# Second layer: the mask products of a slot's scores set directly behind the scores, ahead of the products for row maxima

## The chip, the cores and the metric

The kernel runs on one core of one Trainium2 chip. The metric is the device time of one execution in microseconds (us); the median of the runs shown counts.

## The reference, cut to what matters

Two layers work on `x` of 8 x 512 x 128. Each adds `mixer(xn) * silu(ffn(xn))` to its input, with `xn` the normalised input. The change lies in the second layer, in the attention that is a part of its feed-forward branch:

```python
q = concat([q_nope, rope(q_rope)]); k = concat([kv, rope(k_rope)])      # 16 heads, 512 rows per batch
att = einsum('bhqd,bhkd->bhqk', q, k) / sqrt(64)
att = where(tril(ones((t, t))), att, -inf)
att = softmax(att, axis=-1)
y = einsum('bhqk,bhkd->bhqd', att, v)
```

The rest of that layer (a second causal attention with one head, experts with a router, norms) and a scan that belongs to the first layer are computed beside it.

## The kernel before, in words

The second layer is written as one list of 24 slots per batch entry, 192 slots for 8 entries. Each engine walks through the same slots in order and takes what is due in each; the other work is tied to slots by a table of numbers. Heads go in quads of four and a quad takes six slots. In a slot TensorE does four things for the attention above:

- `scores(slot)` writes keys by queries for two heads into `bank[1]`, turned, so that the softmax's exponential can be taken over whole rows. It has to wait (`p_ready`) until ScalarE has read the slot before out of the same bank. Rows of the operands are 49 (32 turned, 16 latent and one that carries the row maximum), so the two heads stand at partitions 0 and 64 and their products run side by side in the two halves of the array.
- `maxima(quad, j)` writes queries by keys of a quad that is eight slots (`LEAD`) ahead into `bank[0]`. VectorE takes the row maxima from there (`reduce_maxima`), and they enter the scores later as the 49th row. It waits (`max_used`) until VectorE has read the slot before out of that bank. It uses 48 rows and the same two halves.
- `mask_scores(slot)` adds the causal mask to `bank[1]`, by bf16 products of the identity with a table of -1e30, over all 128 rows of the array. The last of them tells ScalarE (`st_psum`) that the exponential may start.
- `mask_maxima(j)` does the same for `bank[0]`; its last one tells VectorE (`max_psum`).

In every second slot `weigh` then multiplies probabilities by values, with four products side by side in 32 columns of the array each. After that comes the slot's other work: projections, expert products, transposes, most of it over the whole array. The three forms (two halves of 64 rows; the whole array; four strips of 32 columns) are seen in the profile's shapes as 48 or 49 rows, 128\*128 and 128\*32.

`bank[0]` and `bank[1]` each exist once, so a slot's scores, its exponential and the next slot's scores follow each other, and so do the maxima, their reduction and the next maxima. ScalarE begins each slot with the exponential and VectorE with the reduction; behind these stands the slot's other work, in order.

In the first eight slots with maxima (slots -8 to -1) there are no scores, and in the last eight with scores there are no maxima; both stand in the 184 slots between.

Of the kernel before, what the change touches and what calls it, by code (L numbers as in the profile page):

```python
# [1022 lines left out]
def layer1(nc, sems_of_stage, bk, bank, c, x, ys, out, t):  # L1023
# [5 lines left out]
    with ExitStack() as own:  # L1029
# [112 lines left out]
        QUADS, SLOT0, SLOT1 = 4 * B, -SLOTS - 6, SLOTS * B + SLOTS + 2  # L1142

        with nc.Block() as block:
# [90 lines left out]
            def _(pe):  # L1235
# [12 lines left out]
                def keep_clock(to, n):  # L1248

                    for _ in range(n):  # L1250
                        mm(to[:, 0:L], t["ident16"][:], t["mask16"][:].unsqueeze(1).to_broadcast([P, J, P]), start=True, stop=True)

                def scores(slot):
                    quad, r = divmod(slot, 6)
                    kg, pr = divmod(r, 2)
                    b, pair = quad // 4, 2 * (quad % 2) + pr
                    if r == 0:
                        pe.wait_ge(max_in[quad % 2], 16 * (quad // 2 + 1))
                        if quad % 4 == 0:
                            pe.wait_ge(s["kk_ready"], b + 1)  # L1260
                    if slot >= 1:
                        pe.wait_ge(s["p_ready"], slot)
                    for kt, at in key_groups[kg]:
                        n = L - kt * P
                        for par in range(2):
                            rows = slice(64 * par, 64 * par + KD)
                            mm(bank[1][:, par, at:at + n], kk[rows, b % 2, kt * P:(kt + 1) * P],  # L1267
                               q_all[rows, quad // 2 % 3, pair, kt * P:L].bitcast(F32), start=(at == 0), stop=False)

                def masked(to, table, starts):  # L1270

                    if len(starts) == 1:
                        return mm(to[:, starts[0]:starts[0] + P], t["ident16"][:], table[:], start=False, stop=True)  # L1273
                    first, second = (at // P for at in starts)
                    return mm(to.rearrange("p (a w) -> p a w", w=P)[:, first:second + 1:second - first, :], t["ident16"][:],  # L1275
                              table[:].unsqueeze(1).to_broadcast([P, 2, P]), start=False, stop=True)

                def mask_scores(slot):
                    kg = slot % 6 // 2
                    for par in range(2):  # L1280
                        last = masked(bank[1][:, par, :], t["mask_t16"], [at for _, at in key_groups[kg]])
                    last.then_inc(s["st_psum"], 1)
# [18 lines left out]
                def maxima(quad, j):  # L1301
                    pr, g = divmod(j, KG)
                    b, pair = quad // 4, 2 * (quad % 2) + pr
                    if quad == 0 and j < 2:
                        keep_clock(bk(3), 6 if j == 0 else 8)
                    if j == 0 and quad % 2 == 0:
                        pe.wait_ge(q_in[quad % 4 // 2], 96 * (b + 1))
                        pe.wait_ge(s["kr_ready"], b + 1)
                    if 6 * quad + j >= 1:
                        pe.wait_ge(s["max_used"], 6 * quad + j)  # L1310
                    for i, at in query_groups[g]:
                        n = (i + 1) * P
                        for par in range(2):
                            rows = slice(64 * par, 64 * par + KQ)
                            mm(bank[0][:, par, at:at + n], q_all[rows, quad // 2 % 3, pair, i * P:(i + 1) * P], kr[rows, b % 2, 0:n],  # L1315
                               start=(at == 0), stop=False)

                def mask_maxima(j):
                    for par in range(2):
                        last = masked(bank[0][:, par, :], t["mask16"], [at + i * P for i, at in query_groups[j % KG]])  # L1320
                    last.then_inc(s["max_psum"], 1)
# [104 lines left out]
                for slot in range(SLOT0, SLOT1):  # L1426
                    quad, j = divmod(slot + LEAD, 6)
                    if 0 <= slot < SLOTS * B:
                        scores(slot)
                    if 0 <= quad < QUADS:  # L1430
                        maxima(quad, j)
                    if 0 <= slot < SLOTS * B:
                        mask_scores(slot)
                    if 0 <= quad < QUADS:
                        mask_maxima(j)
                    if slot % 2 == 0 and 2 <= slot <= SLOTS * B:
                        quad, kg = divmod(slot // 2 - 1, KG)
# [686 lines left out]
```

## Time and profile before

| | |
|---|---|
| median of 3 runs | 1188.8 us (1187.99 to 1196.42) |
| the profiled execution | 1191.11 us, of which the span from first to last instruction is 1189.3 us |
| TensorE (PE) busy | 1043.3 us, 88% of the span |
| VectorE (DVE) busy | 934.4 us, 79% |
| ScalarE (ACT) busy | 652.7 us, 55% |
| GpSimd (POOL) busy | 302.5 us, 25% |
| granted TensorE clock, mean | 0.946 |

The slots with scores run from about 397 us to 1150 us. The ends of matmuls in this profile are modelled, so a record of a matmul is longer than the time that it keeps the engine: the step from one matmul's start to the next one's says more. An idle time in square brackets stands before the instruction in whose row it is, with what ended it.

### The profile page before, as it was taken

The page shows a single profiled execution, that of the slowest core. Times are in us where ns is not written, and L with a number is a line of the kernel's source. Part 1 is how long each engine was busy: PE and PEld are TensorE (multiplying, and loading weights), DVE is VectorE, ACT ScalarE, POOL GpSimd, SP SyncE. Part 2 cuts the span into 40 slices and gives each one's busy share as a digit, 9 for nine tenths or more (in the row PEclk, how much of TensorE's full clock was granted, in tenths as well). Part 3 has the DMA queues.
Part 4 walks back from the last instruction along what each step waited for, and adds up shares of the span by engine and source line. Part 5 has one row for each costly group of instructions (what it writes and reads, how often), then busy time and mean ns, then how long its engine had stood idle before and what let it go on. Part 6 is the DMA issues. An engine that isn't in the chain of part 4 may idle for free.

```text
span 1189.3 us, 19164 instructions
## 1 busy us (share of the span) xinstructions
PE 1043.3 (88%) x6725; PEld 665.6 (56%) x6725; DVE 934.4 (79%) x1428; ACT 652.7 (55%) x1218; POOL 302.5 (25%) x371
## 2 busy tenths in 40 slices
PE   6669999999977887889899988998989999999887
PEld 6457877878833443454464454555446446446454
DVE  6857888888648878689889989889998998665525
ACT  3647667757322553466635656557654664563632
POOL 2056454555040420320212042042022130100000
PEclk9669999999978778899999999899998999999999
DMA  6758767778236316325424542543633451130020
GB/s 178 223 183 255 220 213 239 230 232 241 80 113 137 112 66 134 98 84 135 119 88 107 143 129 80 106 126 122 127 115 100 125 126 38 37 73 29 15 52 18
DMA packets 96908, 150.16 MB, mean 126 GB/s; under 512 B 26824, under 2 KB 55824, under 8 KB 96752
## 3 DMA queue, kind: packets, MB, share of 16 engines
q1 hardware_dynamic: 73680, 72.26, 23.4%
q0 software_dynamic: 22976, 76.43, 21.3%
q8 instruction: 55, 0.90, 0.3%
q10 hardware_dynamic: 160, 0.26, 0.1%
q14 instruction: 37, 0.30, 0.1%
HBM read 124.27 MB, written 11.54 MB: 114 GB/s over the span
## 4 chain that ended last, share of the span: by engine, by line
PE 32%; DVE 22%; issue 8%; ACT 7%; DMA 2%; POOL 1%; SPq 0%; DVEq 0%; ACTq 0%; POOLq 0%
PE bank L1267 8%; DVE neg_max L1815 4%; ACT probs L1589 3%; DVE sc_state L299 3%; PE bank L1357 3%; PE bank L1296 2%; PE bank L1315 2%; PE bank L1352 2%; DVE sc_y L316 2%; PE bank L1273 2%; DVE sc_ub L292 2%; PE bank L1275 1%; PE bank L1348 1%; PE bank L1540 1%; ACT q_kind L1631 1%
## 5 line engine op out<-in xcount | busy, mean ns | idle before, releaser
L1589 ACT ACTIVATE probs<-bank 128x1024 f32<-128x1024 f32 (+1 forms) x192 | 168.9, 880 | 221.2 <-PE bank L1273 151.8
L1815 DVE TENSOR_REDUCE neg_max<-bank 128x2 f32<-128x1024 f32 (+3 forms) x256 | 202.3, 811 | 96.7 <-PE bank L1273 60.5
L1267 PE MATMUL bank<-q_all,kk 49*128 49x512 f32 (+3 forms) x1024 | 196.4, 482 | 33.3 <-ACT probs L1589 26.0
L213 POOL DMA_DIRECT2D sc_bc_wide<-scan_bc x128 | 73.0, 572 | 405.7 <-DVE sc_ub L292 196.1
L1267 PEld LDWEIGHTS bank<-q_all,kk 49*128 49x128 f32 x1024 | 84.6, 189 | 131.8 <-ACT probs L1589 58.1
L796 PE MATMUL bank<-xcol,wst 128*128 128x256 f32 x624 | 149.6, 383 | 0.6 <-ACT xcol L858 0.6
L299 DVE TENSOR_TENSOR_SCAN sc_state<-sc_a,sc_ub 128x1024 f32<-128x1024 f32 x64 | 145.8, 2279 | 0.0
L917 POOL DMA_INDIRECT xrow<-sorted_in,token_of x78 | 103.3, 1324 | 118.5 <-PE bank L783 63.3
L1315 PE MATMUL bank<-kr,q_all 48*128 48x512 f32 (+3 forms) x512 | 112.0, 473 | 21.9 <-DVE neg_max L1815 20.9
L796 PEld LDWEIGHTS bank<-xcol,wst 128*128 128x128 f32 x624 | 114.1, 193 | 13.5 <-issue 0.9
L942 DVE SCALAR_TENSOR_TENSOR hid<-bank,wst,gel 128x256 f32<-128x256 f32 x156 | 67.3, 473 | 37.3 <-issue 24.0
L1296 PE MATMUL bank<-probs,vaug 128*32 128x512 f32 (+3 forms) x1024 | 93.1, 460 | 0.0
L292 DVE TENSOR_TENSOR sc_ub<-sc_u,sc_bc_wide 128x1024 f32<-128x1024 f32 x64 | 78.0, 1219 | 16.1 <-DMA sc_bc_wide<-scan_bc 14.2
L1769 POOL DMA_INDIRECT expert_out<-sorted_out,slot x64 | 75.9, 1187 | 54.2 <-POOLq L139 35.1
L251 ACT ACTIVATE sc_a<-sc_dt,neg_a 128x511 f32<-128x511 f32 x128 | 84.2, 711 | 6.0 <-PEq L699 4.6
L812 PE MATMUL bank<-w,hid 128*128 x624 | 84.9, 279 | 0.5 <-DVE hid L942 0.5
L812 PEld LDWEIGHTS bank<-w,hid 128*128 128x128 f32 x624 | 77.1, 191 | 11.6 <-issue 7.6
L1315 PEld LDWEIGHTS bank<-kr,q_all 48*128 48x128 f32 x512 | 48.1, 196 | 56.7 <-DVE neg_max L1815 38.8
L871 ACT ACTIVATE gel<-bank,wst 128x256 f32<-128x256 f32 x156 | 64.6, 477 | 22.9 <-PE bank L796 22.3
L309 DVE TENSOR_TENSOR sc_ub<-sc_state,sc_bc_wide 128x1024 f32<-128x1024 f32 x56 | 67.9, 1213 | 0.0
L316 DVE TENSOR_TENSOR sc_y<-sc_y,sc_ub 128x1024 f32<-128x1024 f32 x56 | 67.9, 1213 | 0.0
L1273 PEld LDWEIGHTS bank<-mask_t,ident 128*128 128x128 bf16 x256 | 14.7, 98 | 46.4 <-issue 42.0
(324 smaller groups left out, 1744.3 us busy)
## 6 DMA issues: line engine op xcount, KB each, us to landing
sc_bc_wide<-scan_bc POOLq DMA_DIRECT2D x128, 512.0 KB, 5.0
wst<-in_wexp SPq DMA_DIRECT2D x39, 512.0 KB, 3.8
rec_wide<-head_recips SPq DMA_DIRECT2D x31, 256.0 KB
p_t<-gates_turned SPq DMA_DIRECT2D x14, 512.0 KB, 6.5
q_all<-p_t SPq DMA_DIRECT2D x48, 128.0 KB, 4.5
q_all<-q_kind SPq DMA_DIRECT2D x46, 128.0 KB, 4.2
sorted_out<-xrow SPq DMA_DIRECT2D x7, 640.0 KB, 6.3
rows_all<-in_x SPq DMA_DIRECT2D x8, 256.0 KB, 5.0
```

What stands on the lines that cost most here:

```text
L251: last = self.nc.scalar.activation(self.v["a"][:, n % 2, j, 1:L], self.v["dt"][:, 1:L], ACT.Exp, scale=self.neg_a[:, state:state + 1])
L292: self.nc.vector.tensor_tensor(v["ub"][:], v["u"][:].unsqueeze(1).to_broadcast([P, PER, L]), v["bc_wide"][:, n % 2, 0, :, :], ALU.mult).th ...
L299: self.nc.vector.tensor_tensor_scan(merged(v["state"][:]), merged(v["a"][:, n % 2, :, :]), merged(v["ub"][:]), 0.0, ALU.mult, ALU.add).the ...
L316: self.nc.vector.tensor_tensor(v["y"][:], v["y"][:], v["ub"][:], ALU.add).then_inc(s["sc_add"], 1)
L796: last = mm(bk(inner(m)[half])[:, i * ROWS:(i + 1) * ROWS], wst[:, w % WB, half * FF + f * P:half * FF + (f + 1) * P], xcol[:, w % 3, :], ...
L812: last = mm(bk(5)[:, r * P:(r + 1) * P], hid[:, m % 4, i, r * P:(r + 1) * P], w2[:, bass.ds(e * FF + f * P, P)], start=False, stop=(f == F ...
L917: nc.gpsimd.indirect_dma_start(out=xrow[:, m, :], out_offset=None, in_=xs[0:B * L], in_offset=bass.IndirectOffsetOnAxis(ap=t["token_of"][: ...
L1267: mm(bank[1][:, par, at:at + n], kk[rows, b % 2, kt * P:(kt + 1) * P], q_all[rows, quad // 2 % 3, pair, kt * P:L].bitcast(F32), start=(at ...
L1296: last = mm(bk(4)[row:row + 32, kt * P:L], vaug[:, b % 2, kt, :], probs[:, (6 * quad + 2 * kg + pr) % RING, par, at:at + L - kt * P], star ...
L1315: mm(bank[0][:, par, at:at + n], q_all[rows, quad // 2 % 3, pair, i * P:(i + 1) * P], kr[rows, b % 2, 0:n], start=(at == 0), stop=False)
L1589: af(probs[:, slot % RING, :, 0:width], bank[1][:, :, 0:width], ACT.Exp, scale=0.125).then_inc(s["p_ready"], 1)
L1815: last = v.tensor_reduce(neg_max[:, quad % 2, pr:4:2, i], bank[0][:, :, at:at + (i + 1) * P], AX, ALU.max, negate=True)
```

## The change

For a slot that has both, the order of the four steps was scores, maxima, mask of scores, mask of maxima. It becomes scores, mask of scores, maxima, mask of maxima. With the maxima their waits move too: for VectorE's reduction of the slot before, and, at the start of every second quad, for that quad's query rows and for the keys. Nothing is added or removed.

```diff
@@ -1427,11 +1427,10 @@
                     quad, j = divmod(slot + LEAD, 6)
                     if 0 <= slot < SLOTS * B:
                         scores(slot)
-                    if 0 <= quad < QUADS:
-                        maxima(quad, j)
                     if 0 <= slot < SLOTS * B:
                         mask_scores(slot)
                     if 0 <= quad < QUADS:
+                        maxima(quad, j)
                         mask_maxima(j)
                     if slot % 2 == 0 and 2 <= slot <= SLOTS * B:
                         quad, kg = divmod(slot // 2 - 1, KG)
```

On TensorE, three slots in the middle of the second layer (L1267 scores, L1315 maxima, `mask_t` the mask of scores, `mask` that of maxima, L1296 the product with the values) stood like this before:

```order
L1267 MATMUL bank<-q_all,kk 128x512 x2
L1315 MATMUL bank<-kr,q_all 128x512 x2
L1273 MATMUL bank<-mask_t,ident 128x128 x2
L1273 MATMUL bank<-mask,ident 128x128 x2
L1559 MATMUL bank<-v,p_t 128x128 x10
L1267 MATMUL bank<-q_all,kk 128x384 x2
L1267 MATMUL bank<-q_all,kk 128x128 x2
L1315 MATMUL bank<-kr,q_all 128x384 x2
L1315 MATMUL bank<-kr,q_all 128x128 x2
L1275 MATMUL bank<-mask_t,ident 128x2x128 x2
L1275 MATMUL bank<-mask,ident 128x256 x2
L1296 MATMUL bank<-probs,vaug 32x512 x4
```

The same place now:

```order
L1267 MATMUL bank<-q_all,kk 128x512 x2
L1273 MATMUL bank<-mask_t,ident 128x128 x2
L1315 MATMUL bank<-kr,q_all 128x512 x2
L1273 MATMUL bank<-mask,ident 128x128 x2
L1558 MATMUL bank<-v,p_t 128x128 x10
L1267 MATMUL bank<-q_all,kk 128x384 x2
L1267 MATMUL bank<-q_all,kk 128x128 x2
L1275 MATMUL bank<-mask_t,ident 128x2x128 x2
L1315 MATMUL bank<-kr,q_all 128x384 x2
L1315 MATMUL bank<-kr,q_all 128x128 x2
L1275 MATMUL bank<-mask,ident 128x256 x2
L1296 MATMUL bank<-probs,vaug 32x512 x4
```

The two mask products of the scores moved up over the maxima, so products in halves of the array and products over the whole array now alternate twice in a slot instead of once; scores, maxima and all other work keep their sequence.

The second place is the same engine some slots later, with the waits (the names in brackets are those of an earlier stage that used the same semaphores: `r_decay_ready` is here `p_ready`, `r_weights_psum` is `max_used`). Before:

```order
L1267 MATMUL bank<-q_all,kk 128x256 [waits r_decay_ready]
L1267 MATMUL bank<-q_all,kk 128x256
L1315 MATMUL bank<-kr,q_all 128x512 [waits r_weights_psum]
L1315 MATMUL bank<-kr,q_all 128x512
L1273 MATMUL bank<-mask_t,ident 128x128 x2
L1273 MATMUL bank<-mask,ident 128x128 x2
L1296 MATMUL bank<-probs,vaug 32x384 [waits r_decay_ready]
```

Now:

```order
L1267 MATMUL bank<-q_all,kk 128x256 [waits r_decay_ready]
L1267 MATMUL bank<-q_all,kk 128x256
L1273 MATMUL bank<-mask_t,ident 128x128 x2
L1315 MATMUL bank<-kr,q_all 128x512 [waits r_weights_psum]
L1315 MATMUL bank<-kr,q_all 128x512
L1273 MATMUL bank<-mask,ident 128x128 x2
L1296 MATMUL bank<-probs,vaug 32x384 [waits r_decay_ready]
```

The wait for VectorE's reduction stands behind the mask products of the scores instead of ahead of them. On ScalarE, VectorE, GpSimd and the DMA queue of SyncE nothing changes its place.

## Rows read from the trace of the kernel before

**Rows 1.** Busy time by stretch: stretch, length, engines, granted clock, DMA share, GB/s.

```profile
560.00:780.00 220.00, 197.38 (x1342) 111.67 (x1338) 195.25 (x279) 132.49 (x233) 45.87 (x59) 0.97 0.42 112
780.00:1002.00 222.00, 206.00 (x1459) 118.18 (x1455) 203.85 (x284) 130.78 (x239) 54.42 (x63) 0.98 0.43 111
1002.00:1150.00 148.00, 137.04 (x1009) 76.90 (x1009) 83.44 (x146) 78.33 (x136) 6.01 (x11) 1.00 0.18 44
```

**Rows 2.** Waits from 397 to 1150 us: total, times, longest; the last from 1127 us.

```profile
PE bank L1267 <- ACT probs L1589: 26.0, 41, 2.7
PE bank L1315 <- DVE neg_max L1815: 16.0, 22, 2.4
DVE neg_max L1815 <- PE bank L1273: 55.7, 35, 4.1
DVE neg_max L1815 <- PE bank L1275: 35.9, 24, 5.8
...
PE bank L1267 <- ACT probs L1589: 3.4, 4, 1.1
```

**Rows 3.** Chain that ended last: start, length, engine and line; ten of its pieces.

```profile
399.50 0.21 PE bank L1315 x2
403.22 0.43 PE bank L1315 x2
407.87 0.24 PE bank L1315 x4
464.76 0.80 PE bank L1315 x2
1005.18 0.50 PE bank L1315 x2
1030.30 0.50 PE bank L1315 x4
1118.12 0.24 PE bank L1315 x2
...
1118.62 1.03 ACT probs L1589
...
1126.44 0.12 PE bank L1315 x2
```

**Rows 4.** Timeline of PE: start, length of the group, line, shape, count.

```profile
803.26 0.28 PE L1273 MATMUL bank<-mask,ident 128*128 128x128 bf16 x2
803.37 2.45 PE L1559 MATMUL bank<-v,p_t 128*128 128x128 f32 x20
...
1052.77 0.28 PE L1326 MATMUL bank<-c_ident,neg_max 128*16 128x128 f32 x1
1052.88 2.74 PE L1352 MATMUL bank<-work_b,c_wu 128*128 128x512 f32 x6
...
1093.02 0.28 PE L1273 MATMUL bank<-mask,ident 128*128 128x128 bf16 x2
1093.22 1.07 PE L1296 MATMUL bank<-probs,vaug 128*32 128x384 f32 x16
1094.22 0.28 PE L1326 MATMUL bank<-c_ident,neg_max 128*16 128x128 f32 x1
1094.43 0.70 PE L1267 MATMUL bank<-q_all,kk 49*128 49x256 f32 x4
...
1095.14 0.23 PE L1315 MATMUL bank<-kr,q_all 48*128 48x128 f32 x2
1095.31 0.23 PE L1273 MATMUL bank<-mask_t,ident 128*128 128x128 bf16 x1
```

**Rows 5.** Timeline of PE and DVE in a slot in which DVE is late.

```profile
838.32 0.27 PE L1273 MATMUL bank<-mask,ident 128*128 128x128 bf16 x2
...
839.85 1.21 DVE L1815 TENSOR_REDUCE neg_max<-bank 128x2 f32<-128x1024 f32 x1
...
841.11 0.50 PE L1315 MATMUL bank<-kr,q_all 48*128 48x384 f32 x4 [0.68 <-DVE neg_max L1815]
```

## Prediction

> **What bounds the kernel now.** I read the busy time by stretch first. From 560 to 1002 us TensorE and VectorE are both nearly full: 197.38 and 195.25 us of 220, then 206.00 and 203.85 of 222 [rows 1]. From 1002 to 1150 us, where the scan has ended, VectorE falls to 83.44 of 148 us and TensorE stays at 137.04. The granted clock is 0.97 to 1.00, so slow matmuls are not the matter. Since both engines are full, the list of waits has to tell which one leads when. VectorE's reduction waited for TensorE's masks 35 + 24 = 59 times, for 55.7 + 35.9 us [rows 2]: in these slots TensorE led. TensorE waited for the exponential 41 times (26.0 us, 0.63 us on average; four of these, 3.4 us, lie behind the last maxima, where the change does nothing) and for the reduction 22 times (16.0 us).
>
> The chain that ended last gives the same picture slot by slot. It passes through the maxima (L1315) in 90 of the 184 slots that the change touches. In 47 it stays on TensorE behind the masks (the first at 403.22, the last at 1126.44), in 11 it goes from the masks to VectorE's reduction (407.87 to 1005.18), in 28 from the mask of the scores to the exponential (399.50 to 1118.12), as with the exponential at 1118.62, and in 4 it comes from the reduction into the maxima (464.76 to 1030.30) [rows 3]. 19 of the 28 exponentials lead straight back to the next slot's scores, 9 to other work of ScalarE. In the other 94 slots something else leads, mostly VectorE.
>
> **The change part by part.** *What it saves.* The exponential's start no longer waits for the maxima. On the chain the maxima lengthen the way from scores to mask by 0.12 us (256 columns, 1126.44) and 0.24 (the other two shapes, 407.87 and 1118.12) at full clock [rows 3], 0.20 on average. TensorE then does them under the exponential, where it waited 0.63 us on average. What goes under it is 0.20 us and the price below, 0.19, together 0.39: that fits into the mean wait but not into the shorter ones. I take 0.17 us for each of 28 slots: 4.8 us. Where the chain enters the maxima from VectorE, the masks of the scores are already done when the reduction ends, which saves these products, 0.11 us for two of 128 columns (803.26 to 803.37, [rows 4]) and twice that for 256: 4 slots by 0.15, 0.6 us.
>
> *What it costs.* No instruction is added, but products in halves of the array (scores, maxima) and over the whole array (masks) now alternate once more, and each change of form shows a gap. Two mask products followed by a product over the whole array take 0.11 us from start to start (803.26 to 803.37); the same two followed by products in 32 columns take 0.20 (1093.02 to 1093.22). One transpose followed by a product over the whole array takes 0.11 (1052.77 to 1052.88), followed by the scores, in halves, 0.21 (1094.22 to 1094.43). The other way, maxima in halves and then a mask: 0.17 from the first of two side by side (1095.14 to 1095.31), where 128 columns of one product take 0.055 and the second starts 0.01 later [rows 4]. So a change of form costs about 0.095 us in every direction. Before, a slot paid for it between maxima and masks; now it pays between scores and mask, mask and maxima, maxima and mask: two more, 0.19 us. Where TensorE leads, nothing covers it: 47 + 11 slots by 0.19 are 11.0 us.
>
> The Trainium skill, page TensorEngine Tiling (Array Packing), section Key Properties, states that a change of tiling mode, not of the tile alone, drains TensorE, and so speaks against this change. The steps above agree with it, at 0.095 us a time; the sum goes by them.
>
> *The 94 other slots.* There the price lies under VectorE's work. At 838.32 the masks of the maxima start; the reduction comes only at 839.85, some 1.3 us after they are done, and TensorE then waits 0.68 us for it at 841.11 [rows 5]. The cover is VectorE's other work in the slot. The bounds are nothing and 94 by 0.19, 17.9 us; such a slot being near to the lower end, I take 0.02 us each, 1.9 us, for those with little room.
>
> *What else moves.* The wait for the reduction stands ahead of the maxima as before, and what is queued behind it is now one thing less, since the mask of the scores is out. VectorE gets its maxima 0.19 us later in a slot, which is in the 11 and the 94 above. No DMA and no other queue is passed.
>
> The sum: 11.0 + 1.9 - 4.8 - 0.6 = +7.5 us. From the profiled execution's 1191.1 us that is 1198.6; it lies 2.3 above the median of 1188.8, so for the median I say **1196 us**.
>
> **The rivals.**
>
> *TensorE pays in nearly every slot (slower).* TensorE and VectorE can be one slot apart at most, since each bank of scores and maxima exists once. If VectorE's slack is used up by lag that adds up over several slots (0.19 each against 0.68 after a few of them [rows 5]), half to all of the 94 slots pay too: 8.9 to 17.9 us instead of 1.9, together +14.5 to +23.5, 1203 to 1212 us. For it: TensorE is at 93% of the stretch from 780 us. Against it: in that slot alone there are 1.3 us between the masks and the reduction. It decides from some 35 of the 94 slots on.
>
> *A change of form costs a whole drain (slower).* A lone transpose of 128 columns has a record of 0.28 us while the step is 0.11 [rows 4]: 0.17 us would be its way through the array. Priced so, 58 slots by 0.34 are 19.7 us, +16.2 in all, 1205 us. Against it: three rows show 0.09 to 0.10. The Trainium skill, page TensorE: Matmul & The Clock Gate, section Single matmul latency, gives (398 + N)/2.4 ns for a lone warm matmul; less its step, that is an estimate of 163 ns for the drain, with which the sum would come to +15.4 us.
>
> *The change of form is hidden (no change).* If the array's gap falls into time in which TensorE is held anyway, the savings stand alone: -5.4 us, 1183. For it: a wait follows the second change in the slots with a late reduction. Against it: 58 slots have no such wait.
>
> *The waits go away (faster).* If the earlier exponential lets ScalarE run ahead, TensorE may lose most of the 22.6 us of waits for it in slots with maxima and of the 16.0 for the reduction. With no price that would be up to -38 us, with the price in 58 slots -28: 1151 to 1161; with half of it, 1175. Against it: ScalarE is busy for some 60% of the first two stretches [rows 1] and is off the chain in most slots.
>
> **How the numbers follow.** Chances: the forecast 0.52 (+2 to +11 us), TensorE pays in nearly every slot 0.25, whole drain 0.05, hidden 0.12, waits go away 0.06. One per cent, 11.9 us, is about what a measurement of this kernel can tell from no change. Faster by over 1% holds the last case alone, 0.06 or a little more, 0.07. Within 1%: forecast and hidden, 0.63. Slower by over 1%: the two slower cases, 0.30. The range leaves out the last case and the upper half of the first rival: 1179 to 1209 us.
>
> **What would show it.** In the changed kernel's trace the step from the last mask of the scores to the maxima should be 0.15 us where TensorE does not wait (0.055 and 0.095), and that from the last maxima product to their mask about as now. A slot in which TensorE leads should be 0.19 us longer. TensorE's waits for the exponential should fall from 26.0 us to about 12, and VectorE's waits for the masks of the maxima rise from 91.6 us by 5 to 12. The prediction is wrong if the step is as short as between scores and maxima before, if the waits for the exponential stay, or if VectorE waits in many more than 59 slots, which would be the first rival.

## The result, and the profile after

The changed kernel is slower: 1212.66 us against 1191.69, four executions of each in turn on one chip, a ratio of 1.016 [1.0094, 1.0227]. Timed again beside the experiments it was 1208.28 against 1192.15, 1.0136 [1.0095, 1.0177], that is 16 us more (11 to 21). The forecast of 1196 was too low: the first median lies above the range of 1179 to 1209, the repeat just inside its upper end, and the loss is twice the 7.5 us forecast. The direction was right, and changes of form are what costs, but the price of a slot was set too low. The profiled execution took 1214.82 us with a span of 1213.0. Two slow executions are left out of the comparisons below, one of split (1235.42 us) and one of the halves in the new order (1242.47).

The stretches of [rows 1] in the changed kernel (columns as there):

```profile
560.00:780.00 220.00, 204.85 (x1296) 107.75 (x1296) 191.10 (x276) 130.56 (x227) 45.77 (x57) 0.97 0.42 110
780.00:1002.00 222.00, 213.96 (x1415) 112.02 (x1409) 200.69 (x280) 131.55 (x240) 55.06 (x65) 0.99 0.43 114
1002.00:1150.00 148.00, 145.37 (x1009) 77.70 (x1011) 90.46 (x154) 76.34 (x134) 5.66 (x10) 1.00 0.16 38
```

TensorE is 7 to 8 us busier in each stretch, at the same clock, and has 15, 8 and 3 us to spare where it had 23, 16 and 11. VectorE does less per stretch in the first two: it is now held up. The shares that the page of the profile gives for the chain that ended last say the same:

```profile
PE 40%; DVE 19%; issue 6%; ACT 5%; DMA 1%; POOL 1%; SPq 0%; DVEq 0%; ACTq 0%; POOLq 0%
```

Before, TensorE had 32% of it, VectorE 22% and ScalarE 7%. The chain passes through the maxima in 102 slots instead of 90; counted over all slots with scores it stays on TensorE in 87 instead of 50 and leads to the exponential in 9 instead of 33.

The waits that answer to [rows 2], from 390 to 1180 us because the program ends later:

```profile
DVE neg_max L1814 <- PE bank L1273: 64.7, 47, 4.6
DVE neg_max L1814 <- PE bank L1275: 41.8, 27, 7.2
PE bank L1267 <- ACT probs L1588: 13.6, 24, 2.4
...
PE bank L1315 <- DVE neg_max L1814: 8.0, 11, 3.2
```

TensorE's waits for the exponential and for the reduction have halved, as the change lets one expect. VectorE's for the masks of the maxima rose from 93.7 us (61 times, read over the same 390 to 1180 us, which takes in two waits ahead of the 397 us of [rows 2]) to 106.5 (74 times). So TensorE waits 20 us less and the kernel is still longer: TensorE itself has become longer.

Where, a single slot shows. This is TensorE's timeline in the changed kernel (start, length of the group, shape, count), in a slot with scores in 256 columns and maxima in 512 that is followed by the product with the values:

```profile
1109.74 0.70 PE L1267 MATMUL bank<-q_all,kk 49*128 49x256 f32 x4 [0.58 <-ACT probs L1588]
1110.38 0.28 PE L1273 MATMUL bank<-mask_t,ident 128*128 128x128 bf16 x2
1110.59 0.50 PE L1315 MATMUL bank<-kr,q_all 48*128 48x512 f32 x2
1111.03 0.28 PE L1273 MATMUL bank<-mask,ident 128*128 128x128 bf16 x2
1111.24 1.07 PE L1296 MATMUL bank<-probs,vaug 128*32 128x384 f32 x16
```

And the same kind of slot in the kernel before, the one whose end is in [rows 4]:

```profile
1092.03 0.70 PE L1267 MATMUL bank<-q_all,kk 49*128 49x256 f32 x4 [1.00 <-ACT probs L1589]
1092.38 0.58 PE L1315 MATMUL bank<-kr,q_all 48*128 48x512 f32 x2
1092.90 0.28 PE L1273 MATMUL bank<-mask_t,ident 128*128 128x128 bf16 x2
```

From the scores to the product with the values it is 1.50 us now (1109.74 to 1111.24), and was 1.19 (1092.03 to 1093.22). The step that I had named, from the last mask to the maxima, is as forecast: 0.21 for two masks of 0.055 and the change. The step behind the maxima is longer than its parts: 0.43 us (1110.59 to 1111.03), where 512 columns stream in 0.21 and the change takes 0.10. Some 0.12 is left over. (Before, the starts were 0.52 apart, 1092.38 to 1092.90, but there the record of the maxima begins some 0.18 before the last pass of the scores has streamed.)

The weight loads of the same two slots tell what it is (PEld, columns as above). Before:

```profile
1092.03 0.30 PEld L1267 LDWEIGHTS bank<-q_all,kk 49*128 49x128 f32 x4 [1.18 <-ACT probs L1589]
1092.36 0.19 PEld L1315 LDWEIGHTS bank<-kr,q_all 48*128 48x128 f32 x2
```

After:

```profile
1109.74 0.30 PEld L1267 LDWEIGHTS bank<-q_all,kk 49*128 49x128 f32 x4 [0.76 <-ACT probs L1588]
1110.37 0.11 PEld L1273 LDWEIGHTS bank<-mask_t,ident 128*128 128x128 bf16 x2 [0.33 <-issue]
1110.59 0.19 PEld L1315 LDWEIGHTS bank<-kr,q_all 48*128 48x128 f32 x2
```

Before, the weights of the maxima were loaded at 1092.36, while the last pass of the scores, in the same form, still streamed. Now the load begins at 1110.59 with its own product, behind the change of form, and nothing covers it.

Over all slots of a kind, taken where no wait falls into the slot (17 to 30 of each kind in each kernel), the medians from the scores to what follows the slot are, in ns (384 stands for products of 384 and of 128 columns, and their mask products have 256 columns; the others have 128):

```
columns of scores/maxima, what follows   before   changed  split  halves, old order  halves, new order
256/384, product over the whole array      1214      1513   1515               1219               1270
256/512, product with the values           1198      1500   1500               1104               1164
384/256, product over the whole array      1529      1830   1831               1534               1537
384/384, product with the values           1846      2148   2147               1757               1758
512/256, product with the values           1505      1812   1808               1419               1474
512/512, product over the whole array      1532      1832   1834               1536               1590
```

It is 0.30 us in all six kinds, whatever the columns, where I had put 0.19. The three columns on the right belong to the experiments.

### The profile page after: what moved, and what is told of

Its sections match the earlier page's. It is cut to its first block, busy times and chain, and to the rows that moved or that the text cites. A ratio compares the mean times of both kernels' runs of the same rounds, so it can differ in the third digit from the quotient of the medians.

```text
span 1213.0 us, 19164 instructions
## 1 busy us (share of the span) xinstructions
PE 1096.4 (90%) x6725; PEld 665.3 (55%) x6725; DVE 935.5 (77%) x1428; ACT 654.5 (54%) x1218; POOL 300.9 (25%) x371
## 4 chain that ended last, share of the span: by engine, by line
PE 40%; DVE 19%; issue 6%; ACT 5%; DMA 1%; POOL 1%; SPq 0%; DVEq 0%; ACTq 0%; POOLq 0%
PE bank L1267 9%; PE bank L1296 4%; PE bank L1315 4%; DVE sc_state L299 3%; DVE neg_max L1814 3%; PE bank L1357 3%; PE bank L1273 3%; PE bank L1348 2%; PE bank L1352 2%; PE bank L1275 2%; ACT probs L1588 1%; DVE sc_ub L292 1%; PE bank L1338 1%; DVE sc_ub L309 1%; DVE sc_y L316 1%
## 5 line engine op out<-in xcount | busy, mean ns | idle before, releaser
L1267 PE MATMUL bank<-q_all,kk 49*128 49x512 f32 (+3 forms) x1024 | 200.0, 489 | 16.7 <-ACT probs L1588 13.6
L1267 PEld LDWEIGHTS bank<-q_all,kk 49*128 49x128 f32 x1024 | 86.0, 193 | 116.0 <-ACT probs L1588 45.4
L1315 PE MATMUL bank<-kr,q_all 48*128 48x512 f32 (+3 forms) x512 | 92.1, 397 | 13.5 <-DVE neg_max L1814 11.5
L1296 PE MATMUL bank<-probs,vaug 128*32 128x512 f32 (+3 forms) x1024 | 93.2, 460 | 0.0
L1315 PEld LDWEIGHTS bank<-kr,q_all 48*128 48x128 f32 x512 | 44.6, 190 | 44.9 <-issue 18.2
```

The lines of the kernel that those rows point to most:

```text
L1296: last = mm(bk(4)[row:row + 32, kt * P:L], vaug[:, b % 2, kt, :], probs[:, (6 * quad + 2 * kg + pr) % RING, par, at:at + L - kt * P], star ...
```

## The experiments

Two explanations stood against each other. A: TensorE's own slot has become longer by 0.30 us, two changes of form and a weight load that can no longer be made ahead. C: the order itself costs, because the maxima come later or the moved waits hold up other work; then it must stay when the price of the forms is taken away. B, in some expectations, stands between them: 0.19 us for the forms, and the rest as in C.

**The changed kernel again.** No edit.

> The changed kernel once more, timed in more rounds, since its loss is near to what a measurement can tell. Both theories expect what was measured at first, 1.2 to 2.0% over the kernel before. If it comes out within 1%, the forecast stood and there is little to explain.

1208.28 us, 1.0136 [1.0095, 1.0177]. Its waits repeat the first profile: 13.6 us in 24 waits for the exponential, 104.0 in 71 of VectorE for the masks. The slowdown is real, and 16 us is the number to explain.

**The price without the earlier exponential (split).** The first mask product of the scores goes ahead of the maxima, the second stays behind them: as many changes of form as in the changed kernel, but the exponential starts no earlier than before.

```diff
+                def mask_scores(slot, par):
+                    last = masked(bank[1][:, par, :], t["mask_t16"], [at for _, at in key_groups[kg]])
+                    if par == 1:
+                        last.then_inc(s["st_psum"], 1)
...
                         scores(slot)
+                        mask_scores(slot, 0)
                     if 0 <= quad < QUADS:
                         maxima(quad, j)
                     if 0 <= slot < SLOTS * B:
-                        mask_scores(slot)
+                        mask_scores(slot, 1)
```

> The order of before, but of the two mask products of the scores the first goes ahead of the maxima, the second stays behind them. The exponential starts where it did, the maxima are masked where they were, no wait is moved; only the form of the array changes two more times in a slot. Theory A (two more changes of form and a weight load that nothing covers cost about 0.3 us in a slot in which TensorE leads, and some 5 us came back from the earlier exponential): as slow as the changed kernel or some us slower, +18 to +27 us. Theory B (the form change costs the 0.19 us that I took, and the rest of the loss comes from the maxima and VectorE's reduction being late): +8 to +13 us. Theory C (the loss comes from the moved waits and the later maxima alone): within 3 us of before.

1224.35 us, 1.0262 [1.022, 1.0305]: 31 us more than before (26 to 36) and 15 more than the changed kernel, at or above the upper end of theory A's 18 to 27 and far from B and C. TensorE's timeline in a slot with 256 and 384 columns:

```profile
1120.05 0.70 PE L1267 MATMUL bank<-q_all,kk 49*128 49x256 f32 x4
1120.69 0.23 PE L1273 MATMUL bank<-mask_t,ident 128*128 128x128 bf16 x1
1120.85 0.50 PE L1315 MATMUL bank<-kr,q_all 48*128 48x384 f32 x4
1121.28 0.23 PE L1273 MATMUL bank<-mask_t,ident 128*128 128x128 bf16 x1
1121.35 0.38 PE L1275 MATMUL bank<-mask,ident 128*128 128x256 bf16 x2
1121.57 2.84 PE L1362 MATMUL bank<-wvo,o 128*128 128x128 f32 x24
```

1.52 us, where it was 1.21: the price in the slot is that of the changed kernel, with another order. One mask product to the maxima takes 0.16 (1120.69 to 1120.85), the maxima to the next mask again 0.43. TensorE still waits for the exponential:

```profile
PE bank L1267 <- ACT probs L1590: 24.1, 39, 2.4
```

So the price doesn't hang on which mask stands ahead, and the earlier exponential does pay something back: in the sum's own terms the 28 exponential slots now pay 0.30 instead of saving 0.17 and the 4 others 0.30 instead of saving 0.15, together 15 us, and 15 were measured. The two parts of it can't be told apart in this run.

**The price taken away (halves, old and new order).** Each mask product over 128 rows becomes two over 64, so that it has the form of scores and maxima. The identity and both masks are needed with their halves exchanged for that: six small copies on VectorE at the start of the layer (the expectation counts more). The first kernel keeps the order of before, the second has the changed order.

```diff
+                    rows = slice(64 * par, 64 * par + 64)
+                    ident_of, mask_of = (t["ident16"][rows, :], table[rows, :]) if half == 0 else (turned16[rows, 0, :], swapped[rows, :])
...
-                    for par in range(2):
-                        last = masked(bank[1][:, par, :], t["mask_t16"], [at for _, at in key_groups[kg]])
+                    for half in range(2):
+                        for par in range(2):
+                            last = masked(bank[1][:, par, :], t["mask_t16"], turned16[:, 2, :], [at for _, at in key_groups[kg]], par, half)
```

> The order of before, but the masks are added in the same form as scores and maxima: in each half of the array two products of 64 rows, one after the other, instead of one of 128. Nothing changes form inside a slot. Twelve small copies at the start of the layer (six on VectorE) lay the tables out for it. Theory A: the change between maxima and masks goes, the one behind the masks stays where a full product or the product with the values follows; where the next scores or the product with the values follow directly one change or more is saved, 0.1 to 0.3 us in some 30 slots led by TensorE: 3 to 9 us faster than before. Theory C: no difference from before.

> The changed order (mask of the scores directly behind the scores, then maxima and their mask) with the masks in halves as in the run beside it, so that the order is changed and the form is not. Theory A: the price is gone and the savings of the earlier exponential stand, 3 to 8 us faster than the order of before with masks in halves, 6 to 15 us faster than before. Theory B: some loss stays, +5 to +10 us against the order of before with masks in halves. Theory C: the whole loss stays, some +20 us against it.

1192.69 us in the old order, 0.9997 [0.9976, 1.0018], and 1191.75 in the new, 0.9992 [0.9966, 1.0019]. With one form from scores to masks the changed order costs nothing that the time shows. The gains that both expectations named, 3 to 9 us and 6 to 15 us against before, did not come. TensorE in the new order, the kind of slot shown first, with the weight load of its maxima:

```profile
1093.61 0.70 PE L1268 MATMUL bank<-q_all,kk 49*128 49x256 f32 x4 [0.86 <-ACT probs L1595]
1094.14 0.23 PE L1276 MATMUL bank<-mask_t,ident 64*128 64x128 bf16 x2
1094.20 0.22 PE L1276 MATMUL bank<-turned 64*128 64x128 bf16 x2
1094.23 0.48 PE L1319 MATMUL bank<-kr,q_all 48*128 48x512 f32 x2
1094.55 0.23 PE L1276 MATMUL bank<-mask,ident 64*128 64x128 bf16 x2
1094.62 0.22 PE L1276 MATMUL bank<-turned 64*128 64x128 bf16 x2
1094.77 1.07 PE L1300 MATMUL bank<-probs,vaug 128*32 128x384 f32 x16
...
1094.20 0.19 PEld L1319 LDWEIGHTS bank<-kr,q_all 48*128 48x128 f32 x2
```

And in the old order:

```profile
1095.52 0.70 PE L1268 MATMUL bank<-q_all,kk 49*128 49x256 f32 x4 [1.01 <-ACT probs L1596]
1095.87 0.58 PE L1319 MATMUL bank<-kr,q_all 48*128 48x512 f32 x2
1096.29 0.23 PE L1276 MATMUL bank<-mask_t,ident 64*128 64x128 bf16 x2
```

The same sequence with the masks in halves, 1.16 us instead of 1.50. This is what speaks against C: the waits and the late maxima are the same, and the 16 us are gone.

The 0.03 us from the last mask to the maxima does not mean that the load is free again. It starts with the last masks (1094.20), and these stream for only 0.055 us. From the scores to the masks behind the maxima it is 0.94 us in the new order (1093.61 to 1094.55), 0.83 without the score masks' own 0.11, and 0.77 in the old (1095.52 to 1096.29), where the scores cover the load: 0.06 is left open. The table says the same: the new order has 0.05 to 0.06 us more in the four kinds of slot whose score masks have 128 columns, and nothing more in the two with 256, whose 0.107 us cover the whole load.

The time doesn't show the saving, though: new against old order is -0.6 us with the interval from -4 to +3, where my sum had -5.4, or some -3 with that uncovered load in two thirds of the 58 slots. TensorE's waits for the exponential fell only from 24.6 us in 38 waits to 20.2 in 35. Nor does the 0.09 us that the halves save in slots followed by the values show in the time; if a half of the 47 chain slots are of that kind it is 2 us, less than the interval.

**The change in even slots, and in odd slots.** Half of the change each, to see where the price falls and whether it adds up.

```diff
+                    early = slot % 2 == 0
                     if 0 <= slot < SLOTS * B:
                         scores(slot)
+                        if early:
+                            mask_scores(slot)
                     if 0 <= quad < QUADS:
                         maxima(quad, j)
-                    if 0 <= slot < SLOTS * B:
+                    if 0 <= slot < SLOTS * B and not early:
                         mask_scores(slot)
```

(and `slot % 2 == 1` in the other)

> The change in every second slot only: in even slots (behind whose masks the product with the values follows) the mask of the scores goes ahead of the maxima, in odd ones the order is that of before. Theory A (each slot pays for two more changes of form and an open weight load where TensorE leads): TensorE leads in most even slots, since the product with the values lies under the exponential, so more than half of the loss, +9 to +14 us. If the loss sat in a few places of the layer, it would not divide between even and odd.

> The change in odd slots only. Theory A: here TensorE often waits for the exponential, which then starts some 0.2 us earlier and covers part of the price: +2 to +7 us; even and odd together about the loss of the whole change, 16 us.

Even 1195.89, 1.0033 [1.0018, 1.0048], 4 us; odd 1204.04, 1.0101 [1.0073, 1.013], 12 us. Together 16, the whole change: within the intervals the price adds up slot by slot, as expected. Which half has more of it came out the other way round from what I expected. TensorE's waits in the two, even first:

```profile
PE bank L1267 <- ACT probs L1592: 20.8, 31, 2.7
PE bank L1315 <- DVE neg_max L1818: 10.9, 21, 2.1
```

```profile
PE bank L1267 <- ACT probs L1592: 18.2, 31, 2.4
PE bank L1315 <- DVE neg_max L1818: 18.0, 28, 3.2
```

In the even kernel TensorE waits 7 us less for the reduction than in the odd one, and 3 us more for the exponential. That is 4 us, about as much as lies between the two profiled executions (1200.62 and 1204.15), but half of the 8 between the medians; why the even slots can pay more of the price out of waits is not settled.

**The other pair exchanged (mask_swap).** The mask of the maxima goes ahead of the mask of the scores, all else as before. No change of form is added; VectorE's reduction is free earlier, the exponential later.

```diff
                         maxima(quad, j)
+                        mask_maxima(j)
                     if 0 <= slot < SLOTS * B:
                         mask_scores(slot)
-                    if 0 <= quad < QUADS:
-                        mask_maxima(j)
```

> The order of before, but the masks of the maxima ahead of those of the scores: the exponential starts 0.11 to 0.22 us later, the reduction as much earlier, and no form changes more often. It tells what the start of the exponential is worth. By the prediction's saving (0.17 us in 28 slots for a start 0.20 us earlier) a start 0.15 us later costs some 4 us, and the earlier reduction gives back up to 2: +1 to +5 us. If the exponential's start is worth little: within 1 us.

1197.54 us, 1.005 [1.0021, 1.0078]: 6 us more (2.5 to 9), though the slots are as long as before (1198 ns in the second row of the table). TensorE waits more for the exponential:

```profile
PE bank L1267 <- ACT probs L1588: 30.2, 47, 2.7
```

The exponential starts later by the mask of the maxima, 0.11 or 0.22 us, and 28 slots by 0.17 would be 4.8 us. But the 6 us are the mean of two groups: five of the ten executions took 1191.7 to 1194.4 us and five 1200.6 to 1204.1. The profiled one, 1191.96, is of the first group and as fast as before, although TensorE waits 4 us more in it. So this run agrees with the size of my saving term without showing it; what parts the two groups stays open.

**The change of form by itself (forms).** Test products into a bank that is idle at that time, in a slot where TensorE has time to spare; nothing uses their results. One execution, read from its trace.

```diff
+                    for _ in range(4):
+                        whole()
+                        halves(t["ident16"][:], t["mask16"][:])
...
+                    for _ in range(4):
+                        whole()
+                        halves(ident[:], ident[:])
```

> The kernel before with test products where TensorE is idle for some 4 us, ahead of the third slot with maxima; their results are used by nothing. Single products over the whole array alternate with pairs in halves, first with bf16, then with fp32 weights. From start to start, by theory A: from a product over the whole array to a pair 0.15 us (0.055 and 0.095); from a pair with bf16 weights to the next product over the whole array 0.17 to 0.20; from a pair with fp32 weights 0.30 (0.107 for two passes, 0.095, and 0.10 for a weight load that could not be made ahead). If the change costs a drain alone, the pair with fp32 weights takes 0.20.

TensorE's timeline in that stretch (L1254 a product over the whole array, L1259 a pair in halves, first in bf16, then in fp32):

```profile
378.31 0.23 PE L1259 MATMUL bank<-mask,ident 64*128 64x128 bf16 x2
378.48 0.23 PE L1254 MATMUL bank<-mask,ident 128*128 128x128 bf16 x1
378.64 0.23 PE L1259 MATMUL bank<-mask,ident 64*128 64x128 bf16 x2
...
379.67 0.23 PE L1254 MATMUL bank<-mask,ident 128*128 128x128 bf16 x1
379.83 0.49 PE L1259 MATMUL bank<-c_ident 64*128 64x128 f32 x4
380.26 0.23 PE L1254 MATMUL bank<-mask,ident 128*128 128x128 bf16 x1
...
381.58 1.39 PE L1259 MATMUL bank<-c_ident 64*128 64x128 f32 x20
382.72 0.37 PE L1337 MATMUL bank<-kr,q_all 48*128 48x256 f32 x2
```

Whole to pair takes 0.16 and pair to whole 0.17, each 0.055 of streaming and 0.11 of change. The fp32 pair takes 0.43. My expectation of 0.30 counted its two passes at 0.107 together; each takes 0.11, the step between the later ones of the 20 products at 381.58, and the first of them there 0.21. So 0.43 is 0.22 of streaming and 0.21 on top, 0.10 more than the bf16 pair: the same remainder as behind the maxima, in products of other data and another size that wait for nothing.

The type alone is not the cause, and the trace of before shows it. The first pass of an fp32 product of 128 columns over the whole array takes 0.11 us behind a mask of 256 columns (L1362), 0.165 behind one of 128 (L1559, at 803.37) and 0.21 behind the product with the values, across a change of form (L1362). Inside one form the load goes under what streams ahead, as far as that reaches; across a change nothing covers it.

## Why the prediction was wrong

The step that failed is the cost term, "two more, 0.19 us". Its parts were right: a change of form does cost some 0.10 us in either direction, and there are two more. What it left out is a third part, the weight load of the maxima, 0.10 to 0.11 us: the price of a slot is 0.30. I took the price of entering maxima in halves from two rows that can't show a load: scores behind a transpose, where I looked only to the start of the first pass (0.21), and a maxima-to-mask step (0.17) whose weights had been loaded at 1094.97, under the maxima's first product. Yet the trace of before had it: behind a change of form the first pass of the scores takes 0.53 us in 512 columns, where a pass of 512 columns inside its own group takes 0.43 (L1352, the group at 1052.88). In the product with the values, whose weights have 32 columns, the first pass takes only some 0.03 more than the second (0.347 against 0.322 in 384 columns). A start-to-start step across one boundary can't show it; the whole group, compared with the same group inside its own form, does.

The Trainium skill, page TensorE: Matmul & The Clock Gate, section LDWEIGHTS (loading the stationary operand), states that a load takes the number of its columns divided by 1.2, in ns; by an estimate from that page 128 columns are 107 ns and 32 are 27. For fp32 weights the runs agree with both, 0.11 and 0.03; bf16 weights of 128 columns left only 0.01 open in forms. In its section The mechanism it states that loads are pulled ahead of products in flight only where they go to other rows or to the background buffer. Before's load at 1092.36 is one that was pulled ahead; the one at 1110.59, across a change of form, was not.

With 0.30 for 0.19 my sum is 58 by 0.30, 17.4, and 1.9 - 4.8 - 0.6: +13.9 us. Measured: +16 (11 to 21). This sum was made with the measured slots at hand, and its saving of 5.4 us is still the estimate. The other steps:

- *Step from mask to maxima, 0.15.* Right: 0.16 behind one mask in split, 0.21 behind two. "From the last maxima product to their mask about as now" was wrong: that is where the load shows.
- *Waits for the exponential from 26.0 to about 12.* Right: 13.6, in 24 waits.
- *The saving of 5.4 us.* Neither shown nor refuted directly (-0.6, interval -4 to +3, in halves); split and the mean of mask_swap fit its size, and neither shows it alone.
- *94 slots nearly free.* About right. VectorE waits 13 us more, in 13 more slots (10 and 10 in the repeat), at the upper end of the 5 to 12 given. That points to the first rival in some of the slots, fewer than the 35 from which I had it decide; it may hold the 2 us that the new sum leaves open, which lie inside the interval.
- *The whole drain.* Its time, 1205, came nearest, for another reason: the change itself measured 0.11 at most in forms, not 0.17; that its time comes so near is chance.
- *The change of form is hidden* and *the waits go away*: the waits did halve, but every slot became longer by 0.30 on TensorE, and the chain now stays on that engine in 87 of 192 instead of 50.

None of the experiments beats the kernel before; the two in halves can't be told from it, to within 0.4%.

## What to carry to other kernels

Group TensorE's products by the rows that they use: a product over the whole array set between two in halves costs not only both changes but the weight load behind each, which inside one form goes under the product ahead as far as that one streams. Before moving products on the engine that leads, price the group that moves as a whole, against the same group inside its own form, not the step at one boundary. An earlier start for another engine is worth only the waits that it ends on the chain, here about 5 us by my estimate, against 17 of price.

## What the runs showed of the hardware

- A change between products in halves of the array and products over the whole array takes 0.10 to 0.11 us in either direction, on top of streaming (forms); with fp32 weights of 128 columns behind it there is 0.10 to 0.11 more, with 32 columns some 0.03 (before), with bf16 of 128 columns 0.01 (forms).
- Inside one form an fp32 load of 128 columns is covered only as long as the product ahead streams: behind a bf16 mask of 256 columns nothing of it shows, behind one of 128 some 0.05 us (before, and the halves in the new order).
- A mask product of 128 rows written as two of 64, two side by side, takes the same time on TensorE as the whole one (starts 0.06 us apart from 1094.14 to 1094.20) and needs no change of form next to scores and maxima.
